# A two-lane GRU on one core: loops over eight steps instead of four, rings of four gather buffers, embeddings transposed unsplit

**Trace summary.** The page is one execution under the profiler, slowest core; times in us unless marked ns, Lnnn a source line. Parts: engine busy times, 40 slices in busy tenths (PEclk is TensorE's granted clock), DMA queues, the critical chain, the costliest instruction groups (busy, mean ns, idle before and its releaser), DMA issues.

```text
span 804.3 us, 21600 instructions
## 1 busy us (share of the span) xinstructions
PE 751.0 (93%) x6058; PEld 693.2 (86%) x6058; DVE 646.7 (80%) x2395; ACT 517.8 (64%) x1968; POOL 559.7 (70%) x703
## 2 busy tenths in 40 slices
PE   1179999999999999999999999999999999999998
PEld 0169989998988999889898999899999998999997
DVE  7868878887877888777788888888888887888885
ACT  1137767676766777666666676666676766677774
POOL 6767767776766777667676777677777776777773
PEclk9989999999999999999999999999999999999999
DMA  2673765554585555737848543343357443443333
GB/s 85 80 29 36 30 36 37 37 37 28 36 33 30 37 37 36 32 32 36 36 31 34 37 37 33 31 38 36 34 33 35 38 34 31 37 36 35 32 36 33
DMA packets 31666, 29.54 MB, mean 37 GB/s; under 512 B 11434, under 2 KB 22828, under 8 KB 31660
## 3 DMA queue, kind: packets, MB, share of 16 engines
q0 software_dynamic: 17344, 18.13, 46.6%
q1 hardware_dynamic: 14316, 11.36, 5.3%
HBM read 28.06 MB, written 1.38 MB: 37 GB/s over the span
## 4 chain that ended last, share of the span: by engine, by line
POOL 27%; issue 23%; PE 23%; DMA 20%; POOLq 1%; DVE 1%; ACT 0%; DVEq 0%
POOL x_raw L370 24%; DMA x_raw<-in_L_rec_embedding_dram,item_now 20%; PE RC L473 8%; PE U L473 4%; POOL item_now L366 2%; PE RC L454 2%; PE RC L450 2%; PE RC L452 2%; PE xT L443 2%; PE U L454 1%; PE U L450 1%; PE U L452 1%; POOLq L408 1%; PE U L540 0%; DVE x_split L758 0%
## 5 line engine op out<-in xcount | busy, mean ns | idle before, releaser
L370 POOL DMA_INDIRECT x_raw<-in_L_rec_embedding_dram,item_now x536 | 518.2, 967 | 212.5 <-issue 191.0
L806 DVE TENSOR_TENSOR rh<-r_gate,h 128x128 f32<-128x128 f32 x520 | 155.2, 299 | 89.8 <-ACT r_gate L572 81.5
L473 PE MATMUL RC<-rh,w_h 128*128 128x128 f32 x1040 | 214.7, 288 | 12.5 <-DVE rh L806 12.4
L572 ACT ACTIVATE r_gate<-RC 128x128 f32<-128x128 f32 x521 | 144.6, 278 | 124.7 <-PE RC L473 108.7
L473 PE MATMUL RC<-h,w_h 128*128 128x128 f32 x1042 | 217.8, 291 | 0.1
L473 PE MATMUL U<-h,w_h 128*128 128x128 f32 x1040 | 206.5, 280 | 0.0
L580 ACT ACTIVATE cand<-RC 128x128 f32<-128x128 f32 x520 | 144.5, 278 | 86.3 <-PE RC L473 85.0
L450 PE MATMUL RC<-x_parts,w_x_hi 128*128 128x256 f32 x523 | 191.6, 366 | 1.9 <-DMA bias_rows<-ended_dram 1.5
L830 DVE SCALAR_TENSOR_TENSOR fresh<-u_gate,cand 128x128 f32<-128x128 f32 x521 | 152.5, 293 | 34.1 <-ACT cand L580 26.1
L473 PEld LDWEIGHTS RC<-rh,w_h 128*128 128x128 f32 x1040 | 158.8, 192 | 18.7 <-DVE rh L806 15.5
L835 DVE TENSOR_TENSOR h<-kept,fresh 128x128 f32<-128x128 f32 x521 | 152.4, 293 | 17.1
(11 more groups left out here) (120 smaller groups left out, 618.6 us busy)
## 6 DMA issues: line engine op xcount, KB each, us to landing
x_raw<-in_L_rec_embedding_dram,item_now POOLq DMA_INDIRECT x536
turn_now<-turn_dram SPq DMA_DIRECT2D x66, 128.0 KB
bias_rows<-ended_dram SPq DMA_DIRECT2D x132, 1.0 KB
ranked<-sorted_dram SPq DMA_DIRECT2D x1, 516.0 KB, 3.6
records<-in_r_item_his_dram SPq DMA_DIRECT2D x1, 512.0 KB, 5.1
ended_dram<-ended SPq DMA_DIRECT2D x5, 64.0 KB, 3.3
len_row_i<-in_r_seq_lens_dram SPq DMA_DIRECT2D x1, 256.0 KB, 3.1
turn_dram<-turns SPq DMA_DIRECT2D x2, 128.0 KB, 3.7
```

What stands on the lines that cost most here:

```text
L370: pool.indirect_dma_start(x_raw[j][:, c, :], None, embedding[:, :], bass.IndirectOffsetOnAxis(item_now[j][:, c:c + 1], 0)).then_inc(s_x[j] ...
L473: return nc.tensor.matmul(out_cols, w_h[:, w], operand, start=False, stop=True, skip_group_check=True)
L572: nc.scalar.activation(r_gate[lane][:, :], RC[lane][j][:, r_col(step)], ACT.Sigmoid).then_inc(s_r[lane], 1)
L806: nc.vector.tensor_tensor(rh[lane][:, :], r_gate[lane][:, :], h[lane][:, :], ALU.mult).then_inc(s_rh[lane], 1)
```

**Starting point.**

| | before |
|---|---|
| time, median of 3 (lowest to highest) | 807.02 us (806.97 to 807.07) |
| the profiled execution's own time / its span | 806.05 us / 804.3 us |
| PE (TensorE matmul) busy | 751.0 us, 93% |
| PEld (TensorE weight load) busy | 693.2 us, 86% |
| DVE (VectorE) busy | 646.7 us, 80% |
| POOL (GpSimd) busy | 559.7 us, 70% |
| ACT (ScalarE) busy | 517.8 us, 64% |
| mean granted TensorE clock | 0.996 |

**Reference program.**

```python
def step(h, inp):                       # x = embedding[item_his], T = 256 steps
    xt, m = inp                         # m: step < seq_len
    xh = jnp.concatenate([xt, h], axis=-1)
    g = jax.nn.sigmoid(xh @ gate_kernel + gate_bias)      # [64+128, 2*128]
    r, u = jnp.split(g, 2, axis=-1)
    xrh = jnp.concatenate([xt, r * h], axis=-1)
    c = jnp.tanh(xrh @ cand_kernel + cand_bias)
    h_new = u * h + (1.0 - u) * c
    h = jnp.where(m[:, None], h_new, h)
    return (h, None)
```

**Change tried.** The loops run over two quads (eight steps, four halves) instead of one, with the first quad ahead of the loop. GpSimd's index and gather buffers become rings of four. ScalarE's rounding and VectorE's subtraction move behind the transposes: TensorE transposes the two steps of a lane in one block of 128 columns (two transposes per half instead of four), ScalarE rounds 64 rows per step straight from PSUM into the operand (two casts per half instead of three), and VectorE subtracts once per step, also from PSUM, into the other 64 rows of the operand (two subtractions per half instead of one). In the operand, step 0 has the high part in rows 0 to 63 and step 1 in rows 64 to 127; the weights hold x's rows twice, so either fits. x is transposed one half ahead instead of two, and lane 1's x products for reset, candidate and update stand in the first step of their own half; lane 0's stay in the second step of the half before. The gathers are released by a TensorE product behind the transposes. The loads of the turning masks and mask rows are waited for and issued per quad as before, in the new loops.

```diff
-        item_now = [sb(f"item_now{j}", [P, 4], I32) for j in range(2)]
-        x_raw = [sb(f"x_raw{j}", [P, 4, D], F32) for j in range(2)]
-        x_split = [sb(f"x_split{j}", [P, 4, 2, D], F32) for j in range(2)]
-        x_parts = [sb(f"x_parts{j}", [P, COLS], F32R) for j in range(2)]
+        item_now = [sb(f"item_now{b}", [P, 4], I32) for b in range(RING)]
+        x_raw = [sb(f"x_raw{b}", [P, 4, D], F32) for b in range(RING)]
+        x_parts = [sb(f"x_parts{j}", [P, LANES, HALF_STEPS, P], F32R) for j in range(2)]
...
# GpSimd
-            with pool.Fori(0, n) as q:
-                for j in range(2):
-                    pool.wait_ge(s_lo, 2 * q + j + 3)
-                    gathers(j, 2 * q + j + 4, (q + j + 2) * 64, items, q * QUAD_STEPS + (j + 5) * HALF_STEPS)
+            with pool.Fori(0, m) as d:
+                for b in range(RING):
+                    after = (b + 1) % RING
+                    pool.wait_ge(s_raw, 4 * d + b + 1)
+                    pool.sem_inc(s_item_seen, 1)
+                    pool.wait_ge(s_item_now, 4 * d + RING + b + 1)
+                    pool.sem_inc(s_item_seen, 1)
+                    for c in range(3):
+                        gather(b, c)
+                    pool.wait_ge(s_x[after], 64 * d + 64 + 64 * (b // 3))
+                    take_items(after, items, 8 * d + 2 * (RING + 1 + b))
+                    gather(b, 3)
...
# TensorE
-            def transposes(j, lane):
-                for c in range(lane * HALF_STEPS, (lane + 1) * HALF_STEPS):
-                    rows = x_split[j][:, c, :, :].rearrange("b t d -> b (t d)")
-                    last = nc.tensor.transpose(xT[j][:, c * P:(c + 1) * P], rows, ident[:, :])
+            def transposes(j, b, landed):
+                pe.wait_ge(s_x[b], landed)
+                for l in range(LANES):
+                    rows = x_raw[b][:, l * HALF_STEPS:(l + 1) * HALF_STEPS, :].rearrange("b s d -> b (s d)")
+                    last = nc.tensor.transpose(xT[j][:, l * P:(l + 1) * P], rows, ident[:, :])
                 return last
...
+            def half(j, s, buffer, x_landed, ended_landed):
+                i = 1 - j
+                update(0, 0)
+                transposes(i, buffer, x_landed).then_inc(s_xT, 2)
+                x_reset(j, 1).then_inc(s_raw, 1)
+                candidate(j, 0, 0, s)
+                x_candidate(j, 1)
+                reset(j, 0, 1, s)
+                pe.wait_ge(s_kept[1], s + 1)
+                x_update(j, 1).then_inc(s_xu, 1)
+                update(0, 1)
+                reset(j, 1, 0, s + 1)
+                candidate(j, 0, 1, s)
+                update(1, 0)
+                pe.wait_ge(s_lo, s + 2)
+                pe.wait_ge(s_end[i], ended_landed)
+                x_reset(i, 0)
+                candidate(j, 1, 0, s + 1)
+                x_candidate(i, 0)
+                reset(j, 1, 1, s + 1)
+                pe.wait_ge(s_kept[0], s + 2)
+                x_update(i, 0)
+                update(1, 1)
+                reset(i, 0, 0, s + 2)
+                candidate(j, 1, 1, s + 1)
...
-            with pe.Fori(0, n) as q:
-                for j in range(2):
-                    i = 1 - j
-                    k = 2 * q + j
-                    s = q * QUAD_STEPS + j * HALF_STEPS
-                    update(0, 0)
-                    x_candidate(j, 1)
-                    candidate(j, 0, 0, s)
-                    pe.wait_ge(s_kept[1], s + 1)
-                    x_update(j, 1).then_inc(s_xu, 1)
-                    reset(j, 0, 1, s)
-                    update(0, 1)
-                    x_wait(i, k + 1, (q + j + 1) * 16)
-                    x_reset(i, 0)
-                    pe.wait_ge(s_lo, k + 3)
-                    transposes(j, 0)
-                    reset(j, 1, 0, s + 1)
-                    candidate(j, 0, 1, s)
-                    update(1, 0)
-                    transposes(j, 1).then_inc(s_xT, 1)
-                    x_reset(i, 1)
-                    candidate(j, 1, 0, s + 1)
-                    x_candidate(i, 0)
-                    reset(j, 1, 1, s + 1)
-                    update(1, 1)
-                    pe.wait_ge(s_kept[0], s + 3)
-                    x_update(i, 0)
-                    reset(i, 0, 0, s + 2)
-                    candidate(j, 1, 1, s + 1)
+            for k in range(2):
+                half(k, k * HALF_STEPS, k + 1, 64, 16 * ((k + 1) // 2) + 16)
+            with pe.Fori(0, m) as d:
+                for i in range(RING):
+                    half(i % 2, 8 * d + 2 * i + 4, (i + 3) % RING, 64 * d + 64 * ((i + 3) // RING) + 64,
+                         32 * d + 16 * ((i + 3) // 2) + 16)
...
# ScalarE
-            def high_part(j, k, landed, transposed):
-                act.wait_ge(s_x[j], landed)
-                act.wait_ge(s_xT, transposed)
-                nc.scalar.copy(x_split[j][:, :, 0, :].bitcast(F32R), x_raw[j][:, :, :]).then_inc(s_hi, 1)
-            def operand(j, lane, k):
-                act.wait_ge(s_xT, k + 1)
-                nc.scalar.copy(x_parts[j][:, pair(lane)], xT[j][:, pair(lane)]).then_inc(s_parts, 1)
+            def high_part(j, step):
+                rows = step_rows(step)
+                return nc.scalar.copy(x_parts[j][rows, :, step, :],
+                                      xT[j][rows, 0:LANES * P].rearrange("p (l b) -> p l b", l=LANES))
...
+            def half(j, s):
+                update(0, 0, s)
+                act.wait_ge(s_xT, s + 1)
+                high_part(1 - j, 0).then_inc(s_hi[0], 2)
+                candidate(j, 0, 0, s)
+                reset(j, 0, 1, s)
+                high_part(1 - j, 1).then_inc(s_hi[1], 2)
+                update(0, 1, s)
...
# VectorE
-            def low_part(j, k):
-                dve.wait_ge(s_hi, k + 1)
-                nc.vector.tensor_tensor(x_split[j][:, :, 1, :], x_raw[j][:, :, :], x_split[j][:, :, 0, :],
-                                        ALU.subtract).then_inc(s_lo, 1)
+            def low_part(j, step):
+                rows = step_rows(step)
+                whole = xT[j][rows, 0:LANES * P].rearrange("p (l b) -> p l b", l=LANES)
+                return nc.vector.tensor_tensor(x_parts[j][step_rows(1 - step), :, step, :], whole,
+                                               x_parts[j][rows, :, step, :].bitcast(F32), ALU.subtract)
...
+            def half(j, s, turning, last_of_1, row_before, row_after):
+                for step in range(HALF_STEPS):
+                    now = s + step
...
+                    reset(0, now)
...
+                    blend(1, now + 1)
+                    if step == 0:
+                        keep(0, now)
+                        new_state(1, now + 1)
+                        dve.wait_ge(s_hi[0], now + 1)
+                        low_part(1 - j, 0)
+                    else:
+                        new_state(1, now + 1)
+                        keep(0, now)
...
+                    blend(0, now + 1)
+                    new_state(0, now + 1)
+                    reset(1, now)
+                    if step == 0:
+                        dve.wait_ge(s_hi[1], now + 1)
+                        low_part(1 - j, 1).then_inc(s_lo, 2)
+                    keep(1, now)
```

More of the change, by code:

```diff
@@ L53, in gru_kernel @@
     COPY_BITS = 4
-    EARLY = 4 * HALF_STEPS
+    MAX_DOUBLES = (MAX_QUADS - 1 + 1) // 2
+    RING = 4
+    EARLY = RING * HALF_STEPS
     assert EARLY <= 2 * QUAD_STEPS
@@ L188, in gru_kernel @@
         s_turn_seen = sem("turn_seen")
+        s_sp_seen = sem("sp_seen")
         s_loads_over = sem("loads_over")
-        s_x = [sem(f"x_landed{j}") for j in range(2)]
+        s_x = [sem(f"x_landed{b}") for b in range(RING)]
         s_end = [sem(f"ended_landed{j}") for j in range(2)]
+        s_xT_first = sem("first_xT_ready")
+        s_hi_first = sem("first_hi_ready")
+        s_lo_first = sem("first_lo_ready")
         s_xT = sem("xT_ready")
-        s_hi = sem("hi_ready")
+        s_hi = [sem(f"hi_ready{h}") for h in range(HALF_STEPS)]
         s_lo = sem("lo_ready")
-        s_parts = sem("x_parts_ready")
+        s_raw = sem("x_raw_transposed")
         s_xu = sem("x_update_done")
@@ L224, in pair, with step_rows @@
             return slice(lane * HALF_STEPS * P, (lane + 1) * HALF_STEPS * P)
+        def step_rows(step):
+            return slice(step * D, (step + 1) * D)
         def r_col(step):
@@ L290, in _ @@
             sp.wait_ge(s_turns_out, 16)
-            load_turn(0)
+            load_turn(1)
             for blk in range(1, TURN_BLOCKS):
@@ L297, in _ @@
                 store_ended(blk)
-            n = quads(sp)
+            m = doubles(sp)
             sp.wait_ge(s_ended_out, 16 * MASK_BLOCKS)
             sp.wait_ge(s_turns_out, 16 * TURN_BLOCKS)
-            with sp.Fori(0, n) as q:
-                sp.wait_ge(s_turned, q + 1)
-                load_turn(q + 1)
-                for j in range(2):
[L305 to L309, removed]
+            for k in range(2):
+                sp.wait_ge(s_xu, k + 1)
```

(137 more changed lines are left out.)

94 lines of the change are left out of this document (23 added, 71 removed).

**Forecast.** The prediction took TensorE's work to bound the loop. Savings of 29 us (transposes), 5 (late gathers) and 3 (loop ends) made 37, new stalls cost 10: 807 - 37 + 10 = 780 us, between 767 and 799.

**Outcome.** The edit cost 0.98% of the run time.

The kernel after takes 814.52 us (median; 814.33 to 815.21) against 807.0 us before: a ratio of 1.0098, 95% interval 1.0081 to 1.0115. It is slower by 1%. The profiled execution took 815.21 us, its span is 813.4 us.

What follows compares the result with a forecast made beforehand.

Steps and rivals of the forecast that it cites:

- In the loop TensorE sets the pace: Stretch of 118 halves in the old kernel's loop: TensorE is busy 669.9 of 680 us, 5.68 of 5.76 us per half.
- 29 us for two transposes per half: TensorE in each of 130 halves: dropping two of four transposes saves 0.22 us of issue, 29 us in all.
- 5 us for late gathers: TensorE's 10.1 us idle in the stretch, partly from late gathers: four buffers should take about half, 5 us.
- 3 us for half as many loop ends: Loop ends: half as many of them should save some 3 us more.
- 10 us for new stalls, 0.08 us per half: VectorE's two subtractions between the recurrent chains' operations, TensorE waiting for the second: new stalls add 0.08 us per half, 10 us.
- The way to the other side: One subtraction per half fully on the recurrent chain adds 54 us, no loop or gather gains: about 832 us; slower had 0.09.

**Why the prediction was wrong.**

The prediction was 780 us, a gain of 27; measured were 814.5 us against 807.0, a loss of 7.5.

**Main cause.** In the new kernel the loop is bound not by TensorE's work but by the chain of a lane's state through TensorE, ScalarE and VectorE. The change took 0.22 us per half (two steps of both lanes) from TensorE and gave VectorE a second 0.42 us subtraction; both subtractions now stand among the operations that make the state. With both subtractions and their waits left out the new kernel takes 798.6 us instead of 814.5 us, so they cost 16 us. Its transposes are worth next to nothing: with one of the two left out it takes 814.9 us, measured beside the 798.6, and with two added 817.3 us where it takes 816.0 us unchanged. Against this stands one real gain of the change: late gathers no longer stop the loop. With two of four gathers left out the old kernel takes 787.1 us instead of 805.4, the new one 812.4 instead of 816.0.

**"In the loop TensorE sets the pace", so that what is taken from it shortens the loop.** This step failed first. It took 669.9 us of matmul busy time in 680 us as the engine's load. But the records of matmuls overlap: one lasts 0.39 us and the next can start 0.22 us behind it. The busy time even rose, to 676.8 us, when half of the transposes went. Added up by the spacing of products that wait for nothing (0.22 us before another product of h or r*h, 0.14 before an x product, 0.44 for the three x products), a half has 5.24 us of TensorE work before and 5.02 after, an estimate from the timelines, and took 5.74 and 5.83 us. Follow lane 0 around a half, over its four products that need the state (a reset and a candidate product in each step): in the old kernel the operand had been ready for 0.27 and 0.23 us at two of them, so TensorE did set the pace there, and at the other two TensorE waited. In the new kernel it waits at three. What the step left out is that another engine takes over as soon as TensorE is early. The Trainium skill says in Perfetto Trace Analysis, Identifying the Most-Contended Engine, that matmul busy time "is not a good measure of how close you are to roofline", and names the share of weight loads among the better ones. This trace agrees: the loads were busy 91% of the stretch before and 88% after, so they fell when the work fell.

**29 us for two transposes per half.** Their size, 0.22 us a pair, was right; the new kernel gets nothing for it. In the old kernel a pair stood ahead of lane 0's reset product: in the sampled half h was ready 0.27 us before TensorE came to it. Transposes were never taken out of the old kernel alone, so what that would win is not known. In the new kernel h comes later, and TensorE waits for it there. Each such wait also bares the load of the weights behind it: the second step's candidate product takes 0.48 us instead of 0.39, and the way from it to the next reset product is longer by that. Two transposes put back ahead of it cost 0.13 us there and give 0.10 back behind it. The Trainium skill puts a weight load of 128 columns at columns/1.2 ns, an estimate of 107 ns (TensorE: Matmul & The Clock Gate, LDWEIGHTS). The 0.10 us that a bare load adds here is near it, while the trace's own record of a load of 128x128 f32 weights lasts 0.19 us.

**5 us for late gathers.** Mis-sized: 18 us. The idle time of TensorE in the stretch, 10.1 us, of which half was taken, is not what a late gather costs: the tail of the record before it hides the start of each wait. What showed it were the 14 of 118 halves over 6.2 us, and the wait chain, in which GpSimd and the gathers held 47% before. This term may depend on how fast the transfers are: in later runs the old kernel took 821 us and the new one 816 us, with packets that took 22% more engine time. There the change wins 0.65%.

**3 us for half as many loop ends.** No row was given for this term, and the runs do not show it. In the old kernel, with late gathers out of the way, every second half is 0.09 us longer (5.64 against 5.55, medians), in the new one every fourth is by 0.18 us (5.92 against 5.74), in both between the first reset product and the first candidate product, where the loop begins anew. That is about 6 us for 65 ends and for 32, an estimate.

**10 us for new stalls, 0.08 us per half.** Mis-sized. Against the old kernel without late gathers a half grew from 5.61 to 5.83 us, 0.22 us, and 130 of them make 28 us, although TensorE had less to do. The prediction named the place rightly (both subtractions stand between the operations of the chains, with little slack) but gave the 0.08 us no working. From r*h to the end of h VectorE runs seven operations without a gap, 2.02 us, where it was 1.80 us with six.

**The way to the other side** in the prediction was one subtraction in full on the chain, 54 us. It was the right mechanism at too high a price: two subtractions cost 16 us together.

**The sum as the runs have it**: 805.4, less 18 for gathers, is 787; plus 16 for the subtractions is 803; the new kernel took 814.5. The old kernel had a subtraction too, in another place, and what it cost there was not measured. Of the 11 us that remain, 3.6 us went with two of the new kernel's gathers, the third of which begins with lane 0's blend and stretches it from 0.29 to 0.35 us. The rest, some 8 us, was not isolated. Even with no subtraction at all, and 0.22 us less for TensorE, the new kernel's half without long ones is 5.66 us, the old one's 5.63. The new order loses in two places what it wins in the others: the way from the first reset product to the first candidate product, which now has the transposes in it, takes 1.47 us against 1.27 in the old kernel, and the one from the second candidate product to the next reset product, with its bare weight load, 1.55 against 1.41. The order of the products and of VectorE's other operations changed too, and none of it was undone alone in a way that won time; putting lane 1's reset product back cost 26 us. The 16 us were measured in a run in which transfers were slow and 4 of 118 halves took over 6.2 us, so the subtractions may be worth more: without such halves the mean fell by 0.16 us, which would be 21 us.

**What to carry to other kernels.**

In a recurrence with several lanes, follow one lane around and note for each product what it waited for and for how long it had been ready; work is worth removing only where the operand waits for the engine, and only until the engine that makes the operand becomes the later one. Work for the next inputs that goes to an engine in the middle of the chain can cost more than it saves elsewhere. Judge TensorE by the spacing of its starts and by weight loads, not by matmul busy time. And where an occasional stall by transfers is traded for a steady cost, time both kernels on more than one occasion: the balance moved from +1.0% to -0.65% here.

**What the runs showed of the hardware.**

- A matmul whose semaphore comes late starts with its weights not loaded: 0.48 to 0.49 us for the two passes of a 128x128 f32 product instead of 0.39 us, in every half (medians 0.49 and 0.39).
- A VectorE operation with two semaphore waits ahead of it started 0.11 us after the later one's producer ended, one with a single wait 0.03 us. With both subtractions out the kernel took 805.7 us with their waits kept and 798.6 us, on a later occasion, without them: 7 of the 16 us.
- A subtraction over 64 partitions x 256 out of PSUM takes 0.422 us, over 128 partitions x 256 out of SBUF 0.415 us: half of the rows won nothing here, though the memory that is read differs too.
- A VectorE blend that begins with an indirect gather on GpSimd takes 0.35 us instead of 0.29. The Trainium skill has VectorE and GpSimd share a port pair as an exclusive lock, where the one that starts second is blocked until the first is done (SBUF — State Buffer, SBUF: two separate sides). Here the blend began 0.02 us before the gather and was stretched by 0.06 us, and the gather beside it took 0.94 us: neither was held until the other's end. The stretch belongs to the start of the gather: in the kernel after the 79 such blends within 0.15 us of a gather's start take 0.35 us (median) and the 37 others 0.29, and with both subtractions and their waits out, where the gather begins 0.24 us before the blend, they take 0.29 us.
- The same gathers took 44% of the transfer engines' time in one profile and 54% in another.
